# A decoder layer on one core: VectorE's and ScalarE's order within a tile, GpSimd's side work a tile later, and more padding products

**Profiler page.** How to read it: one execution, slowest core, us unless ns; L and a number is a source line. 1 busy time by engine, 2 the same in 40 slices (tenths; PEclk the granted TensorE clock), 3 DMA queues, 4 the chain that set the end, 5 groups by cost and what they waited for, 6 DMA issues and landing times.

```text
span 559.5 us, 12905 instructions
## 1 busy us (share of the span) xinstructions
PE 500.5 (89%) x4773; PEld 340.3 (61%) x4773; DVE 394.4 (70%) x710; ACT 344.7 (62%) x1042; POOL 198.4 (35%) x263
## 2 busy tenths in 40 slices
PE   4698888988986969769999999999999999999897
PEld 3486666766764434335666666666656666655676
DVE  4477676776776357567878897887887888776342
ACT  1577768767776224665766776676676776566621
POOL 3657657451120143133523523533452452111110
PEclk9899999999999965797999999999999999999999
DMA  5705411121031366367467447556745744610210
GB/s 155 229 4 112 96 31 29 20 37 23 12 55 42 100 154 172 79 170 189 101 164 181 127 138 184 135 137 165 188 110 146 194 106 125 143 60 30 86 57 19
DMA packets 68926, 60.20 MB, mean 108 GB/s; under 512 B 8128, under 2 KB 63232, under 8 KB 68864
## 3 DMA queue, kind: packets, MB, share of 16 engines
q1 hardware_dynamic: 68128, 57.29, 40.1%
q0 software_dynamic: 736, 2.10, 1.6%
HBM read 31.83 MB, written 25.17 MB: 102 GB/s over the span
## 4 chain that ended last, share of the span: by engine, by line
PE 40%; DMA 12%; DVE 4%; ACT 4%; issue 3%; SPq 2%; POOL 2%; ACTq 0%; DVEq 0%; POOLq 0%
PE bank L553 11%; PE bank L539 8%; PE bank L569 6%; DMA o_dram<-ints 6%; PE score L585 4%; PE bank L610 4%; DMA small<-o_dram 4%; DMA k_dram<-small 1%; ACT wide L835 1%; PE bank L678 1%; PE bank L631 1%; DVE small L1052 1%; POOL small L1300 1%; PE bank L402 1%; PE bank L686 1%
## 5 line engine op out<-in xcount | busy, mean ns | idle before, releaser
L835 ACT ACTIVATE wide<-bank 128x512 f32<-128x512 f32 x256 | 139.1, 597 | 53.9 <-PE bank L610 52.7
L1092 DVE TENSOR_REDUCE nmax<-score 128x4 f32<-128x1024 f32 x128 | 154.7, 1217 | 14.4 <-PE score L585 13.8
L539 PE MATMUL bank<-wide,va 128*16 128x256 f32 x1024 | 67.0, 392 | 4.3 <-DVE small L1109 1.2
L610 PE MATMUL bank<-qs,turned 56*128 56x256 bf16 x512 | 53.9, 278 | 3.8 <-ACT wide L835 3.2
L553 PE MATMUL bank<-small,w_gate 128*128 128x128 f32 x352 | 50.4, 286 | 5.2 <-DVE mid L1032 2.9
L585 PE MATMUL score<-turned,qs 56*128 56x256 bf16 x512 | 53.9, 292 | 0.9 <-DMA qs<-q_dram 0.7
L553 PEld LDWEIGHTS bank<-small,w_gate 128*128 128x128 f32 x352 | 42.6, 191 | 15.6 <-ACT small L824 6.7
L1029 DVE SCALAR_TENSOR_TENSOR small<-small,bank 128x256 f32<-128x256 f32 x44 | 18.3, 416 | 45.0 <-ACT small L804 45.0
L553 PE MATMUL bank<-small,w_up 128*128 128x128 f32 x352 | 47.9, 279 | 0.0
L569 PE MATMUL bank<-w_down,mid 128*128 128x256 f32 x168 | 46.4, 398 | 1.3 <-DVE mid L1032 1.2
L751 ACT ACTIVATE small<-score,nmax 128x128 f32<-128x128 f32 x128 | 45.7, 370 | 1.6 <-DVE nmax L938 1.6
(11 more groups left out here) (148 smaller groups left out, 1005.2 us busy)
## 6 DMA issues: line engine op xcount, KB each, us to landing
o_dram<-ints SPq DMA_DIRECT2D x15, 512.0 KB, 5.5
turned<-k_dram SPq DMA_DIRECT2D x32, 224.0 KB
qs<-q_dram SPq DMA_DIRECT2D x32, 224.0 KB
k_dram<-small SPq DMA_DIRECT2D x16, 384.0 KB, 3.7
q_dram<-small SPq DMA_DIRECT2D x16, 384.0 KB, 3.4
small<-o_dram SPq DMA_DIRECT2D x32, 128.0 KB, 2.9
wide<-in_x SPq DMA_DIRECT2D x16, 128.0 KB
x_all<-small SPq DMA_DIRECT2D x16, 128.0 KB
```

The costliest lines, as they stand in the source:

```text
L539: last = mm(bank[6][32 * g:32 * g + 2 * DH2, s * E:(s + 1) * E], va[n % RING][:, kt, 8 * s + 4 * quad + g, :], prob2[quad][:, g, s, kt * E ...
L610: last = mm(bank[4 + s][:, kt * E:(kt + 1) * E], ks[r][rows, k, kt * P:(kt + 1) * P], qs[r][rows, k, :], start=True, stop=True)
L835: nc.scalar.activation(prob2[quad][:, k % 4, s, :], bank[4 + s][:], ACT.Exp).then_inc(sem("prob2_ready"), 1)
L1092: v.tensor_reduce(nmax2[r].rearrange("p (s k a) -> p k s a", s=2, k=SLOTS)[:, k], score[k % 2].rearrange("p s (a t) -> p s a t", a=2), AX_ ...
```

**Starting point.**

- time, median of 3 (lowest to highest): 557.4 us (557.28 to 558.59)
- the profiled execution: its own time, its span: 561.33 us, 559.5 us
- TensorE busy: 500.5 us, 89%
- VectorE busy: 394.4 us, 70%
- ScalarE busy: 344.7 us, 62%
- GpSimd busy: 198.4 us, 35%
- mean granted TensorE clock: 0.96

**Reference program.**

```python
x = x + attn(layernorm(x), w_qkv, w_out)           # 16 heads, causal over 16 positions
x = x + xattn(layernorm(x), ctx, mask, mask, Wq, bq, Wk, bk, Wv, bv)
x = x + ffn(layernorm(x), wq_gate, s_gate, wq_up, s_up, wq_down, s_down)

def xattn(target, source, tmask, smask, ...):      # target, source: (16, 128, 256)
    q, k, v = Wq @ target + bq, Wk @ source + bk, Wv @ source + bv   # 16 heads of 8 rows
    dot = q^T k / sqrt(8)
    mask = tmask[:, :, :, None] * smask[:, :, None, :]
    dot = mask * dot - (1 - mask) * 1e6
    return v @ (softmax(dot) * mask)^T

def ffn(x, ...):                                   # W = (wq - 128) * scale, hidden size 704
    return down(silu(gate(x)) * up(x))
```

**Modification.** VectorE: the sum of y and x and its statistics come right behind the second copy of transposed probabilities and ahead of the reciprocals; mean and variance follow between the reciprocals and the first row maximum; the sum no longer waits for the copy of v, and ScalarE's copy of v waits for the sum in its place. ScalarE: the copy of q stands in the middle of the third group of exponentials, not of the second. GpSimd: the preparation of the mask and of the weights starts one tile later, and the normalisation of the third position (xn2 of n = 2) is moved from slot 3 to slot -13. TensorE: padding products are added at the very start, behind the first transposes, behind v's product of the first position, and in slot -4.

```diff
--- before.py
+++ after.py
@@ -401,8 +401,9 @@
                 for _ in range(products):
                     mm(bank[7][:, 0:width], pad[:, 0:P], pad[:, 0:width], start=True, stop=True)
 
+            pe.wait_ge(sem("consts_set"), 1)
+            keep_busy(2, 256)
             pe.wait_ge(sem("ident_loaded"), 16)
-            pe.wait_ge(sem("consts_set"), 1)
 
             def stage1(at):
                 c, a, b, y = at
@@ -419,6 +420,8 @@
                     for h in range(EH):
                         last = nc.tensor.transpose(bank[0][:, h * P:(h + 1) * P], xn1[c[1]][:, h * P:(h + 1) * P], ident[:])
                     last.then_inc(sem("xt_full"), 1)
+                    if n == 0:
+                        keep_busy(1, 256)
 
                 def scores():
 
@@ -630,6 +633,8 @@
                     for kt in range(2):
                         last = mm(bank[6][:, kt * P:(kt + 1) * P], c_in[n % RING][:, kt * P:(kt + 1) * P], wv2[:], start=True, stop=True)
                     last.then_inc(sem("v_full"), 1)
+                    if n == 0:
+                        keep_busy(3, 512)
 
                 n = due(t, 33)
                 if n is not None:
@@ -688,6 +693,8 @@
                     keep_busy(1, 512)
                 elif m == 1:
                     keep_busy(3, 512)
+                elif m == 2:
+                    keep_busy(1, 512)
                 elif n in (0, 1):
                     keep_busy(4, 512)
 
@@ -745,7 +752,7 @@
                     act.wait_ge(sem("max1_done"), 4 * n + g + 1)
                     at_least(act, sem("pt1_full"), 4 * n + g - 3)
                     for h in range(4):
-                        if h == 2 and g == 1 and a:
+                        if h == 2 and g == 2 and a:
                             q_copied()
                         head = 8 * (h // 2) + 2 * g + h % 2
                         last = nc.scalar.activation(prob1[g][:, h, :], bank[2 + g][:, h * P:(h + 1) * P], ACT.Exp,
@@ -780,7 +787,7 @@
                     if n == 0:
                         act.wait_ge(sem("consts_set"), 1)
                     if y:
-                        act.wait_ge(sem("y1_full"), number(y) + 1)
+                        act.wait_ge(sem("y1_ready"), number(y) + 1)
                     act.wait_ge(sem("v1_full"), n + 1)
                     at_least(act, sem("pv1_done"), n - RING + 1)
                     for odd in range(2):
@@ -941,8 +948,6 @@
 
                     yn, yr = number(y), y[1]
                     dve.wait_ge(sem("y1_full"), yn + 1)
-                    if a:
-                        dve.wait_ge(sem("v1_set"), number(a) + 1)
                     dve.wait_ge(sem(f"x_loaded{yn % X_RING}"), 16 * (yn // X_RING + 1))
                     at_least(dve, sem(f"y_placed{yr}"), 16 * y[0])
                     v.tensor_tensor(y1[yr][:], bank[1][:, E:2 * E], x_tile[yn % X_RING][:], ALU.add).then_inc(sem("y1_ready"), 1)
@@ -952,10 +957,13 @@
                     dve.wait_ge(sem("y1_ready"), yn + 1)
                     v.bn_stats(stats2[:, yn, :], y1[y[1]][:]).then_inc(sem("stats2_set"), 1)
 
-                def moments():
+                def mean():
                     yn = number(y)
                     dve.wait_ge(sem("stats2_set"), yn + 1)
                     v.bn_aggr(mv2[:, yn, :], stats2[:, yn, :]).then_inc(sem("mv2_set"), 1)
+
+                def variance():
+                    yn = number(y)
                     dve.wait_ge(sem("mv2_set"), yn + 1)
                     v.tensor_scalar(mv2[:, yn, 1:2], mv2[:, yn, 1:2], EPS, None, ALU.add).then_inc(sem("var2_set"), 1)
 
@@ -985,34 +993,34 @@
                     ln1_stats(ahead)
                 if b:
                     turned_out(1)
+                if y:
+                    summed()
+                    stats()
+                if b:
                     bn, br = number(b), b[1]
                     dve.wait_ge(sem("prob1_ready"), 4 * bn + 4)
                     at_least(dve, sem("r1_full"), bn - RING + 1)
                     v.reciprocal(rden1_s[:], den1[br][:]).then_inc(sem("rden1_s_set"), 1)
+                if y:
+                    mean()
+                if b:
                     dve.wait_ge(sem("rden1_s_set"), bn + 1)
                     v.tensor_reduce(rden1[br].rearrange("p c (h d) -> p (c h) d", d=DH1),
                                     rden1_s[:].unsqueeze(2).unsqueeze(3).broadcast_to([P, HEADS, DH1, 1]),
                                     AX_X, ALU.max).then_inc(sem("rden1_set"), 1)
+                if ahead:
+                    ln1_mean(ahead)
+                if y:
+                    variance()
+                if ahead:
+                    ln1_var(ahead)
                 if a:
                     row_max(0)
                 if b:
                     turned_out(3)
                 if a:
-                    row_max(1)
-                if y:
-                    summed()
-                if a:
-                    row_max(2)
-                if y:
-                    stats()
-                if ahead:
-                    ln1_mean(ahead)
-                if a:
-                    row_max(3)
-                if ahead:
-                    ln1_var(ahead)
-                if y:
-                    moments()
+                    for g in range(1, 4):
+                        row_max(g)
 
             laid_out(4, TILES, stage1)
             dve.wait_ge(sem("w2_loaded"), 16 * 8)
@@ -1250,18 +1258,18 @@
             def stage1(at):
                 c, _, _, y = at
                 n = number(c) if c else None
-                if n == 1:
+                if n == 2:
                     mask_parts()
-                elif n == 2:
+                elif n == 3:
                     mask_terms(0)
-                elif n == 3:
+                elif n == 4:
                     mask_terms(1)
-                elif n in (4, 5):
-                    rows_filled((q_dram, k_dram)[n - 4], n - 4)
-                elif n in (6, 7, 8):
-                    shifted(n - 6)
-                elif n in (9, 10, 11):
-                    scaled(n - 9)
+                elif n in (5, 6):
+                    rows_filled((q_dram, k_dram)[n - 5], n - 5)
+                elif n in (7, 8, 9):
+                    shifted(n - 7)
+                elif n in (10, 11, 12):
+                    scaled(n - 10)
                 if n and n + 1 < TILES:
                     ln1(n + 1)
                 if y:
@@ -1299,10 +1307,11 @@
                     pool.wait_ge(sem("k_mid_set"), n + 1)
                     g.tensor_tensor(k6[:, 4, :], kr[:], k6[:, 3, :], ALU.subtract).then_inc(sem("k_lo_set"), 1)
 
-                n = due(t, -13)
-                if n is not None and n >= 2:
+                n = 2 if t == -13 else due(t, -13)
+                if n is not None and (n > 2 or t == -13):
                     r = n % RING
                     if n == 2:
+                        pool.wait_ge(sem("xn2_set"), 2)
                         for q in range(RING):
                             pool.wait_ge(sem(f"y_placed{q}"), 16 * len(range(q, TILES, RING)))
                         pool.wait_ge(sem("ln2_placed"), 16 * TILES)
```

**Forecast.** The first phase was taken as bound by the round through ScalarE, TensorE and VectorE, with TensorE's in-order work limiting the gain. Terms: 12.5 + 3.7 + 3.5 = 19.7 us, so 537.5 us, range 528 to 546.

**Effect.** New time over old: 0.948, so faster.

| | before | after |
|---|---|---|
| time, median (lowest to highest) | 558.0 us (557.3 to 561.0) | 529.4 us (529.0 to 530.3) |
| ratio after to before, 95% interval | | 0.948 (0.944 to 0.952) |
| span of the profiled execution | 559.5 us | 527.2 us |
| TensorE busy | 500.5 us, 89% | 489.2 us, 93% |
| VectorE, ScalarE, GpSimd busy | 394.4, 344.7, 198.4 us | 394.6, 344.6, 198.7 us |

The change took 28.6 us off the median. The engines but TensorE do the same busy time as before; it lies closer together.

A forecast was written before the change was run, and what follows sets the result against it.

The forecast's parts named there:

- ScalarE's wait in the middle of its exponentials: First phase: ScalarE stands 1.94 us before its copy of q, waiting for k_wide; claimed that this wait should vanish.
- the tile's new length: First phase: 9.2 us a tile in place of 10.08, 0.9 us off about 14 tiles, 12.5 us in all.
- a floor of 8.8 us: First phase: TensorE, working in order, has 8.8 us of work per tile, from 52.37 us busy in 60 us.
- The start: Kernel start: TensorE's 3.77 us wait for GpSimd's normalised third tile, behind the mask work; delaying that work counted 3.7 us.
- Between the phases: Between the phases: padding fills TensorE's 2.89 us gap and holds the clock, xn2 comes earlier; 3.5 us counted.
- The risk that was named: First phase: VectorE's wait for y's product delays reciprocals and row maximum, say 2.2 us a tile, about 561 us; slower 0.05.

**Why the prediction was right in direction and range, and 8 us short.**

The prediction was 537.5 us, from 528 to 546; measured were 529.4 us, 0.948 of the time before (0.944 to 0.952).

**The main cause, as forecast: ScalarE's wait in the middle of its exponentials.** In the first phase the round from one tile to the next went through ScalarE's exponentials, TensorE's scores and VectorE's first row maximum, and ScalarE stood about 2 us in it ahead of its copy of q, waiting for k_wide, VectorE's product of k with the pair mask. With the change that wait is gone and a tile takes 8.25 us in place of 10.21; 14 tiles make 27.1 us, nearly the whole of the result. Both moves are needed, for the reason given: k_wide has to come sooner, and the copy has to come later. With the copy alone moved ScalarE still waited 0.67 us and a tile took 8.96; with VectorE's order alone it waited 0.99 us and a tile took 9.13; with both, and GpSimd as before, it was 8.25 us and 533.8 us in all.

**The step that was mis-sized: the tile's new length.** It was put at 9.2 us, 0.9 us less than before; it measured 8.25, 1.96 us less than the 10.21 of the tiles in the middle of the phase. That is 27.1 us where 12.5 were forecast. The 9.2 came from a floor of 8.8 us, TensorE's busy time per tile before, with 0.4 us for hand-overs on top. (The busy share was that of tiles of 10.21 us and was multiplied by the 10.08 us of a late one; 10.21 would have made the floor 8.9.) The thought that TensorE would bind was right: with one more product of 0.43 us in each tile, the tile grew by 0.43 us. The floor was wrong, for busy time isn't work. The same products show other busy times per tile in the two traces. Before, over four whole tiles, with TensorE's matmuls and weight loads as the first two busy columns:

```profile
88.74:129.59 40.85, 35.76 (x385) 28.02 (x384) 29.79 (x73) 30.08 (x152) 19.79 (x17) 1.00 0.15 27
```

And after the change, over five whole tiles:

```profile
88.64:129.87 41.23, 41.23 (x481) 35.05 (x482) 37.20 (x87) 37.63 (x190) 18.43 (x19) 1.00 0.15 28
```

Of matmuls (the first busy column) that is 35.76 / 4 = 8.94 us a tile before and 41.23 / 5 = 8.25 us after, in 96 records a tile both times. Weight loads, the second column, give 28.02 / 4 = 7.00 us a tile before and 35.05 / 5 = 7.01 after: that is the same work. The difference lies around the two waits that TensorE had in a tile. The longer of them, before:

```profile
113.22 1.13 PE L495 MATMUL score<-mid,turned 128*128 128x256 f32 x4
115.42 0.66 PE L457 MATMUL score<-ident,small 128*128 128x128 f32 x4 [1.07 <-ACT small L751]
115.92 1.03 PE L508 MATMUL score<-w_out,small 128*128 128x256 f32 x4
```

And the same products after the change:

```profile
92.58 1.13 PE L498 MATMUL score<-mid,turned 128*128 128x256 f32 x4
93.55 0.60 PE L460 MATMUL score<-ident,small 128*128 128x128 f32 x4
93.98 1.03 PE L511 MATMUL score<-w_out,small 128*128 128x256 f32 x4
```

The row of a product runs to the end of its tail, and the next product, where it follows at once, starts inside it: after the change the transposes start 0.97 us behind a product whose row has 1.13 us. Ahead of a wait the row counts in full, 0.16 us more. The transposes behind the wait take longer too: the next product starts 0.50 us behind them in place of 0.43. Some 0.4 us of the 0.7 lie at the second wait, of 0.20 us, in the products of the scores. Why products right behind a wait take longer was not tried. The Trainium skill, in "Perfetto Trace Analysis", section "Identifying the Most-Contended Engine", calls the matmul's busy share a poor measure of how close TensorE is to its limit, since pipelined instructions look smaller in the trace, and names the share of weight loads, beside the share of the peak rate, in its place. This case agrees on the matmuls: by them TensorE was at 88% (35.76 of 40.85) and had 12% to give, and the tile became 19% shorter, as the same products look 0.7 us smaller in the stream without waits. The share of weight loads rose from 69% to 85%; here that was no room either, since at 85% an added product made the tile longer by its whole 0.43 us.

**The start: right, a little small.** The prediction counted 3.7 us for the wait of TensorE on the third tile, which GpSimd normalised only behind the mask work; 5.3 us came. The wait fell from 3.77 to 0.23 us, and what the forecast left out is the clock: before, the granted clock was 0.50 (1.2 GHz) from 24 to 28 us, behind the wait, and after the change it is 1.00 (2.4 GHz). From the third tile's transposes to the second tile's first row maximum there were 2.97 us before (24.89 to 27.86) and 1.67 after (20.88 to 22.55). With GpSimd's two moves alone (mask and weight work a tile later, the third position normalised earlier) the second tile's first row maximum came 4.8 us sooner and the kernel took 552.4 us against 559.1.

**Between the phases: wrong.** 3.5 us were forecast for padding that holds the clock; the stretch from the last tile to the first residual became 1.0 us longer. The first half of the step held: the granted clock stayed at 1.00 up to 180 us, and the scores of the first position went faster, their first and last starts 8.5 us apart (169.82 to 178.33) in place of 12.6 (200.51 to 213.12). Then they stood. The first scores of the second position come 14.5 us behind those of the first before the change (200.51 to 215.01), 14.6 after it (169.82 to 184.43) and 14.8 in the change without its new padding, at a clock of 0.50, where TensorE stood 1.62 us ahead of them. Before the change, also at 0.50, TensorE was busy to within 0.13 us of them, so there they followed its own work. But the transfers were over by then, the load of k among them, which was issued at 209.11 us:

```profile
214.25:214.50 0.25, 0.25 (x2) 0.00 (x0) 0.25 (x1) 0.00 (x0) 0.00 (x0) 0.50 0.00 0
```

The DMA share (the last column but one) is 0.00 from 214.25 us on, 0.76 us ahead of the scores. So a faster TensorE could have gained less than 1 us there before it had to wait for k, an estimate that leaves the transfers where they were. The chain of waits after the change shows that wait:

```profile
171.13 4.48 DMA q_dram<-small
...
178.22 1.38 SPq L355
179.65 4.69 DMA turned<-k_dram
184.43 0.61 PE score L588 x4
```

The load of the second position's k is issued at 178.22 us, in its place in SyncE's list behind the store and reload of q, and lands at 184.34; TensorE waits 5.08 us for it, and the clock that the padding had held falls in that wait (0.71 from 180 to 185 us, of whose 5 us TensorE is busy for 0.57). Without the new padding the change took 526.5 us, 0.946 of before (0.938 to 0.954), and the stretch to the first residual 103.7 us in place of 107.0, so that no gain of the padding is to be seen. What the earlier normalisation of the third position brought was not tried apart. The prediction named the transfers of q and k as what would bind next and still counted 3.5 us.

**The risk that was named did not come.** VectorE now has y's product ahead of its reciprocals in a fixed list; it waits 0.18 us for it in a tile, and the tile is bound elsewhere.

**The sum.** Forecast: 12.5 + 3.7 + 3.5 = 19.7 us, which from 557.4 us gives 537.7, stated as 537.5. In the traces: 27.1 + 5.3 - 1.0 and 0.8 in the second phase, 32.2 us; of the medians 28.6, as the profiled execution of before was 3.3 us above its median. Where in it those 3.3 us lie can't be read from one trace. That 529.4 us still lie inside the range is partly luck: two misses ran against each other. Had the stretch between the phases become 3.5 us shorter, as forecast, and not 1.0 us longer, the time would be about 525 us by this sum, below the range.

**What to carry to other kernels.**

Where two engines with fixed lists hand a tile to and fro, look for the wait in the middle of an engine's list: moving the waiting step later in the one list and its producer earlier in the other are two halves of one change, and here each gave about half. Don't take matmul busy time as the floor of a stream that still has waits in it: here it was 0.7 us too high. Distances between starts come closer where products follow each other at once, but not right behind a wait (the same four transposes took 0.43 us without a wait ahead of them and 0.50 behind one). The time of weight loads, the same per tile in both traces, shows that the work is the same; as a floor its 7.0 us would have been too low by 1.2 us. And before a gap of TensorE is filled to hold its clock, see what the work behind the gap waits for next.

**What the runs showed of the hardware.**

The granted clock followed TensorE's idle time in each of these runs: from 24 to 28 us it was 0.50 in the four kernels whose TensorE had just waited 3.1 to 4.4 us for the third tile, and 1.00 in the four without that wait, and between the phases it fell behind an idle stretch with or without the new padding, only at another place. The stretch from the last tile's first row maximum to the first residual, the same work but for a few padding products and the place of one normalisation, took between 102.2 us (GpSimd's parts alone) and 108.4 us (both moves of the order) over the eight kernels; in each the granted clock falls and comes back at other places, and what decides that was not tried. A difference of 2 or 3 us between two of these kernels therefore says little, while neighbouring tiles in the middle of the first phase repeat to about 0.02 us.
